# A recommendation-model kernel with indirect gathers: one more tile fetched row by row, a new split of the rows, and a new order of the last block and of the top layers

**Profile.** One profiled execution on the slowest core, in us unless ns is written; L12 is line 12 of the kernel. 1 busy time (PEld: TensorE's weight loads), 2 busy tenths in 40 slices (PEclk: granted clock), 3 DMA queues, 4 the chain that ended last, 5 costly groups with the idle time before them and its releaser, 6 DMA issues.

```text
span 523.1 us, 10721 instructions
## 1 busy us (share of the span) xinstructions
PE 375.1 (72%) x1888; PEld 315.2 (60%) x1888; DVE 283.8 (54%) x1141; ACT 88.8 (17%) x368; POOL 378.2 (72%) x406
## 2 busy tenths in 40 slices
PE   2667867767876767867767786775777767886775
PEld 1456756656765655756556675665666556675663
DVE  5156454656455366554556555466635556654474
ACT  1111121212111121121111112121111211112123
POOL 5777777777777777777777777777777777777740
PEclk9955766767576786776777776677856777566578
DMA  4222212222222222222222222222222222222210
GB/s 111 54 58 53 59 52 61 53 60 54 59 53 58 55 55 58 54 58 53 59 54 58 54 59 54 58 53 61 54 57 54 57 56 55 58 53 59 53 37 3
DMA packets 19885, 29.06 MB, mean 56 GB/s; under 512 B 10959, under 2 KB 13264, under 8 KB 19793
## 3 DMA queue, kind: packets, MB, share of 16 engines
q0 software_dynamic: 12800, 26.24, 20.1%
q1 hardware_dynamic: 4246, 1.67, 1.4%
q10 hardware_dynamic: 2760, 0.46, 0.5%
HBM read 28.31 MB, written 0.01 MB: 54 GB/s over the span
## 4 chain that ended last, share of the span: by engine, by line
POOL 49%; PE 20%; issue 19%; DMA 7%; DVE 5%; ACT 0%; POOLq 0%
POOL gathered L274 49%; PE p_wide L557 11%; DMA gathered<-in_emb,rows 7%; PE top_bank L611 5%; PE t_bank L542 2%; DVE dots L462 2%; DVE dots L469 2%; PE top_bank L624 0%; PE p_wide L591 0%; DVE dots L491 0%; DVE top L455 0%; PE top_bank L619 0%; DVE vecs L489 0%; PE t_bank L581 0%; DVE top L449 0%
## 5 line engine op out<-in xcount | busy, mean ns | idle before, releaser
L274 POOL DMA_INDIRECT gathered<-in_emb,rows x400 | 377.5, 944 | 124.8 <-issue 117.8
L462 DVE COPY dots<-p_wide 26x56 f32<-26x56 f32 x992 | 242.4, 244 | 218.2 <-PE p_wide L557 205.3
L557 PE MATMUL p_wide<-vecs 128*128 128x104 f32 x992 | 193.4, 375 | 0.6
L557 PEld LDWEIGHTS p_wide<-vecs 128*128 128x128 f32 x992 | 183.4, 285 | 6.0 <-issue 4.0
L542 PE MATMUL t_bank<-ident,gathered 128*128 128x128 f32 x389 | 113.6, 371 | 91.2 <-DMA gathered<-in_emb,rows 90.4
L294 ACT COPY vecs<-t_bank 128x494 f32<-128x494 f32 (+5 forms) x329 | 77.6, 300 | 391.8 <-PE t_bank L542 223.7
L542 PEld LDWEIGHTS t_bank<-ident,gathered 128*128 128x128 f32 x389 | 62.6, 178 | 135.2 <-DMA gathered<-in_emb,rows 121.3
L611 PE MATMUL top_bank<-dots,tw_pair 128*128 128x128 f32 x224 | 39.6, 349 | 2.7 <-DVE dots L469 2.7
L611 PEld LDWEIGHTS top_bank<-dots,tw_pair 128*128 128x128 f32 x224 | 38.9, 268 | 2.9 <-DVE dots L469 2.9
L624 PE MATMUL top_bank<-top,square_sb 128*1 128x128 f32 x32 | 8.6, 365 | 44.7 <-DVE top L455 44.7
L624 PEld LDWEIGHTS top_bank<-top,square_sb 128*1 128x1 f32 x32 | 1.4, 81 | 48.6 <-DVE top L455 48.6
(11 more groups left out here) (31 smaller groups left out, 53.4 us busy)
## 6 DMA issues: line engine op xcount, KB each, us to landing
direct<-in_emb SPq DMA_DIRECT2D x1172, 0.5 KB
direct<-in_emb ACTq DMA_DIRECT2D x876, 0.5 KB
gathered<-in_emb,rows POOLq DMA_INDIRECT x400, 2.9
tw_pair<-in_pair_weights SPq DMA_DIRECT2D x1, 448.0 KB, 4.5
square_sb<-in_square SPq DMA_DIRECT2D x1, 227.5 KB, 3.0
index_sb<-in_index SPq DMA_DIRECT2D x1, 195.0 KB, 3.1
direct_at<-direct_byte SPq DMA_DIRECT2D x9, 0.5 KB, 2.7
first_sb<-in_first SPq DMA_DIRECT2D x1, 117.0 KB
```

The lines of the kernel that those rows point to most:

```text
L274: nc.gpsimd.indirect_dma_start(gathered[:, par, k, :], None, table, bass.IndirectOffsetOnAxis(rows[:, b * GATHERS + k:b * GATHERS + k + 1] ...
L462: last = nc.vector.tensor_copy(to, at)
L557: last = nc.tensor.matmul(p_wide[m][:, cols:cols + QUADS * FIELDS], four.rearrange("p j f -> p (j f)"), four[:, :, 1:VECS], start=True, st ...
```

**Old kernel.**

| what | value |
|---|---|
| median of three runs | 525.25 us |
| the profiled execution's own time | 525.04 us |
| its span in the profile | 523.1 us |
| granted TensorE clock, mean | 0.713 |
| GpSimd busy | 378.2 us, 72% |
| TensorE matmul busy | 375.1 us, 72% |
| VectorE busy | 283.8 us, 54% |
| ScalarE busy (issues of DMAs not counted) | 88.8 us, 17% |
| one indirect gather | 944 ns busy, x400, 124.8 us idle before them |
| start of the last gather; of the last one of the first block of the last pair | 502.88 us; 489.14 us (at the 1.25 us from start to start that the timeline has) |
| row DMAs | SyncE 1172, ScalarE 876 |
| 12 row DMAs issued in a row by ScalarE | 3.90 us (at 488.39 us) |
| the last 140 row DMAs that the timeline joins on SyncE | 55.28 us, from 439.93 us |
| TensorE's waits for gathered tiles | 90.4 us in 114 waits, the longest 2.8 us |
| TensorE's waits at layer 3 for VectorE's second relu | 44.7 us in 16 waits |
| chain that ended last | GpSimd 49%, TensorE 20%, issue 19%, DMA 7%, VectorE 5% |

**Reference program.**

```python
# 2048 samples, 13 dense inputs, 26 sparse fields, tables of 12500 rows x 128 floats
h = relu(dense_x @ bw1 + bb1)                        # 13 -> 256
x_bottom = relu(h @ bw2 + bb2)                       # 256 -> 128
sparse_embs = emb_tables[field_idx, sparse_x]        # 53248 rows of 512 bytes
combined = concatenate([x_bottom[:, None, :], sparse_embs], axis=1)   # (2048, 27, 128)
interactions = einsum('bfd,bgd->bfg', combined, combined)
x_int = interactions[:, rows, cols]                  # upper triangle, 351 values
x_final = concatenate([x_bottom, x_int], axis=-1)
t = relu(x_final @ tw1 + tb1)                        # 479 -> 128
t = relu(t @ tw2 + tb2)                              # 128 -> 64
return sigmoid(t @ tw3 + tb3)                        # 64 -> 1
```

**Patch.** One more tile, tile 11 of the last block, is fetched row by row: SyncE fetches it in slices of 10 rows, one slice after its rows of each turn. In the other turns ScalarE fetches 64 rows of the tile instead of 56, and SyncE 64 instead of 72. 24 of SyncE's 92 rows of tile 12 of the last block are fetched early. SyncE's loop over the turns becomes straight code. The last block's chunks are 4, 2, 2, 2 (tiles 11 and 12), 1, 1, 1. Layer 2 of pair i-1 moves ahead of the second half of the products of pair i's first block, its relu likewise on VectorE, and layer 3 behind those products. The clearing of `dots` is split in two, the second half behind the first index arithmetic.

```diff
-SP_ROWS, SP_LOADS = 72, (24, 24, 24)
-ACT_LOADS = (28, 28)
-END_SP_ROWS, END_SP_LOADS = 92, (32, 32, 28)
+SLICE = 10
+SP_ROWS, SP_LOADS = 64, (32, 32)
+ACT_LOADS = (32, 32)
+END_SP_ROWS, EARLY_LOADS, END_SP_LOADS = 92, (24,), (24, 24, 20)
...
-    t_last = [(0, 4), (4, 6), (6, 8), (8, 10), (GATHERS - 1, GATHERS), (10, 11), (11, 12)]
+    t_last = [(0, 4), (4, 6), (6, 8), (GATHERS - 2, GATHERS), (8, 9), (9, 10), (10, 11)]
...
# SyncE
-            direct_rows(1, 0, "sp_second")
-            with sp.Fori(1, PAIRS // 2 - 1) as u:
-                direct_rows(2 * u, 1, "sp_loop", True)
-                direct_rows(2 * u + 1, 0, "sp_loop", True)
-            direct_rows(TURNS - 2, 1, "sp_last", True)
-            direct_rows(TURNS - 1, 2, "sp_end", False, END_SP_LOADS)
+            direct_rows(1, 0, "sp1")
+            direct_rows(TURNS - 1, 2, "sp_early", False, EARLY_LOADS)
+            for turn in range(2, TURNS - 1):
+                direct_rows(turn, (turn + 1) % 2, f"sp{turn}", True)
+                slice_rows(SLICE * (turn - 2), min(SLICE, P - SLICE * (turn - 2)))
+            direct_rows(TURNS - 1, 2, "sp_end", False, END_SP_LOADS, sum(EARLY_LOADS))
...
# GpSimd
-                fetched = (DIRECT, LAST) if i == PAIRS - 1 else (DIRECT,)
+                fetched = (DIRECT, LAST - 1, LAST) if i == PAIRS - 1 else (DIRECT,)
...
# ScalarE, a pair (rows issued between its copies)
-                    fetch(half, at[0:6])
+                    fetch(half, at[0:8])
                     vectors(2 * i, 0, 1)
-                    fetch(half, at[6:17])
+                    fetch(half, at[8:20])
                     vectors(2 * i, 0, 2)
-                    fetch(half, at[17:28])
+                    fetch(half, at[20:32])
...
-                    fetch(half, at[0:10])
+                    fetch(half, at[0:11])
...
-                    fetch(half, at[10:19])
+                    fetch(half, at[11:22])
...
-                    fetch(half, at[19:28])
+                    fetch(half, at[22:32])
...
# VectorE, a pair
                 products_kept(pd, 2 * i, 0, 0)
                 if not first:
                     relu1(i - 1)
+                    relu2(i - 1)
                 products_kept(pd, 2 * i, 0, 1)
-                if not first:
-                    relu2(i - 1)
...
-            nc.vector.memset(dots[:], 0.0).then_inc(s_dots_zero, 1)
+            nc.vector.memset(dots[:, 0], 0.0).then_inc(s_dots_zero, 1)
             dve.wait_ge(s_index0, 16)
             table_rows(0, 1, 1)
             table_rows(1, 2, 2)
             direct_addresses()
+            nc.vector.memset(dots[:, 1], 0.0).then_inc(s_dots_zero, 1)
...
# TensorE, a pair
+                if not first:
+                    layer2(i - 1, second)
                 products(2 * i, 0, 1, first)
                 if not first:
-                    layer2(i - 1, second)
+                    layer3(i - 1)
                 if last:
                     last_transposes(1)
-                    layer3(i - 1)
                     last_products(0, 0, 0, 4, end=True)
...
-                    last_products(3, 2, 9, 12, end=True)
+                    last_products(3, 3, 14, 16)
                     last_transposes(5)
-                    last_products(4, 3, 15, 16)
+                    last_products(4, 2, 9, 11)
+                    last_products(5, 2, 11, 12, end=True)
                     last_transposes(6)
-                    last_products(5, 3, 12, 13)
-                    last_products(6, 3, 13, 15, end=True)
+                    last_products(6, 3, 12, 14, end=True)
                 else:
                     hidden_layer(i + 1)
                     transposes(2 * i + 1, 1, 1, i, False)
-                    if not first:
-                        layer3(i - 1)
```

More of the change, by code:

```diff
@@ L77, in dlrm_kernel @@
     ACT_ROWS = P - SP_ROWS
-    assert sum(SP_LOADS) == SP_ROWS and sum(ACT_LOADS) == ACT_ROWS and PAIRS % 2 == 0
-    assert sum(END_SP_LOADS) == END_SP_ROWS and sum(END_ACT_LOADS) == P - END_SP_ROWS
+    assert sum(SP_LOADS) == SP_ROWS and sum(ACT_LOADS) == ACT_ROWS and SLICE * (TURNS - 3) >= P and PAIRS % 2 == 0
+    assert sum(EARLY_LOADS) + sum(END_SP_LOADS) == END_SP_ROWS and sum(END_ACT_LOADS) == P - END_SP_ROWS
     with ExitStack() as ctx:
@@ L95, in dlrm_kernel @@
         tw1_pair = sb("tw1_pair", [P, RUN, TOP1])
-        index_sb = sb("index_sb", [P, (1 + BLOCKS) * GATHERS + 2 * TURNS], I32)
+        index_sb = sb("index_sb", [P, (1 + BLOCKS) * GATHERS + 2 * (TURNS + 1)], I32)
         xT_sb = first_sb[:, 0:SAMPLES]
@@ L115, in dlrm_kernel @@
         rows = sb("rows", [P, BLOCKS * GATHERS], U32)
[L116 to L120, removed]
+        direct_wrap = sb("direct_wrap", [P, TURNS + 1])
+        direct_clip = sb("direct_clip", [P, TURNS + 1])
+        direct_row = sb("direct_row", [P, TURNS + 1])
+        direct_byte = sb("direct_byte", [P, TURNS + 1], I32)
+        direct_at = sb("direct_at", [1, TURNS + 1, P], I32)
         direct = sb("direct", [P, 3, EMB])
+        sliced = sb("sliced", [P, EMB])
         gathered = sb("gathered", [P, 2, GATHERS, EMB])
@@ L158, in dlrm_kernel @@
         s_direct_more = sem("s_direct_more")
+        s_sliced = sem("s_sliced")
         s_direct_sp = [sem(f"s_direct_sp{h}") for h in range(3)]
@@ L179, in dlrm_kernel @@
         table_bytes = emb.rearrange("f v d -> (f v d)").bitcast(U8)
-        IDX = GATHERS + 2 * TURNS
+        IDX = GATHERS + 2 * (TURNS + 1)
         HEAD = IDX + 2 * GATHERS
@@ L221, in _, with direct_rows @@
                 sp.dma_start(direct_at[:, 0, :], direct_byte[:, 0:1]).then_inc(s_direct_first, 16)
-            def direct_rows(turn, half, name, reuse=False, loads=SP_LOADS):
+            def direct_rows(turn, half, name, reuse=False, loads=SP_LOADS, r0=0):
                 if reuse:
@@ L227, in direct_rows @@
                     sp.nop(nofuse=True)
-                r0 = 0
                 for count in loads:
@@ L242, in _, with slice_rows @@
             with nc.allow_non_contiguous_dma("columns of 128 addresses become rows"):
-                for t in range(TURNS // 2, TURNS):
+                for t in range(TURNS // 2, TURNS + 1):
                     sp.dma_start(direct_at[:, t, :], direct_byte[:, t:t + 1]).then_inc(s_direct_more, 16)
             sp.wait_ge(s_direct_at, 16 * (TURNS // 2 - 1))
-            sp.wait_ge(s_direct_more, 16 * (TURNS // 2))
-            direct_rows(1, 0, "sp_second")
-            with sp.Fori(1, PAIRS // 2 - 1) as u:
-                direct_rows(2 * u, 1, "sp_loop", True)
-                direct_rows(2 * u + 1, 0, "sp_loop", True)
-            direct_rows(TURNS - 2, 1, "sp_last", True)
-            direct_rows(TURNS - 1, 2, "sp_end", False, END_SP_LOADS)
+            sp.wait_ge(s_direct_more, 16 * (TURNS // 2 + 1))
+            def slice_rows(r0, count):
+                with ExitStack() as held:
+                    regs = [held.enter_context(sp.register(f"slice{r0 + k}")) for k in range(count)]
+                    sp.load(regs, direct_at[:, TURNS, r0:r0 + count])
+                    for k in range(count):
+                        at = sp.snap(regs[k], donate=True, min_val=0, max_val=(FIELDS * VOCAB - 1) * ROW_BYTES)
+                        sp.dma_start(sliced[r0 + k:r0 + k + 1, :].bitcast(U8),
+                                     table_bytes[bass.ds(at, ROW_BYTES)].rearrange("(a n) -> a n", a=1)
+                                     ).then_inc(s_sliced, 16)
+            direct_rows(1, 0, "sp1")
[4 more added lines that the diff above has]
+            direct_rows(TURNS - 1, 2, "sp_end", False, END_SP_LOADS, sum(EARLY_LOADS))
             most = SAMPLES - PAIR
@@ L396, in _ @@
             act.wait_ge(s_direct_at, 16 * (TURNS // 2 - 1))
-            act.wait_ge(s_direct_more, 16 * (TURNS // 2))
+            act.wait_ge(s_direct_more, 16 * (TURNS // 2 + 1))
             with act.Fori(0, PAIRS // 2 - 1) as u:
@@ L418, in direct_addresses @@
             def direct_addresses():
-                idx = index_sb[:, GATHERS + TURNS:IDX]
+                idx = index_sb[:, GATHERS + TURNS + 1:IDX]
                 nc.vector.tensor_scalar(direct_wrap[:], idx, 0.0, float(VOCAB), ALU.is_lt,
@@ L427, in direct_addresses @@
                 nc.vector.scalar_tensor_tensor(out=direct_row[:], in0=direct_clip[:], scalar=0.0,
-                                               in1=index_sb[:, GATHERS:GATHERS + TURNS], op0=ALU.max,
+                                               in1=index_sb[:, GATHERS:GATHERS + TURNS + 1], op0=ALU.max,
                                                op1=ALU.add).then_inc(s_direct_math, 1)
@@ L495, in _ @@
             direct_addresses()
+            nc.vector.memset(dots[:, 1], 0.0).then_inc(s_dots_zero, 1)
             dve.wait_ge(s_square, 16)
             hidden_relu(0)
-            dve.wait_ge(s_dots_zero, 1)
+            dve.wait_ge(s_dots_zero, 2)
             dve.wait_ge(s_index, 16)
@@ L574, in last_transposes @@
                         at = direct[:, 1, :]
```

(7 more changed lines are left out.)

**Outcome.** New time over old: 0.9970, so close to no change.

| what | before | after |
|---|---|---|
| median, 18 runs of each | 525.26 us | 523.66 us |
| ratio, with its 95% interval | | 0.9970 (0.9963 to 0.9977) |
| the profiled execution's own time | 525.04 us | 523.73 us |
| its span | 523.1 us | 521.7 us |
| granted TensorE clock, mean | 0.713 | 0.793 |

What follows compares the result with a forecast made beforehand. The prediction took GpSimd's pace, a gather every 1.25 us, as the bound up to the last pair, then VectorE's copies. It summed 525.25 - 0.35 (start) - 0.8 (end) = 524.1 us, range 523.0 to 525.2 us.

Steps and rivals of the forecast that it cites:

- its term for the start: Start of the kernel: half of clearing `dots` moves behind the index arithmetic, so gathers start sooner; counted as 0.35 us less.
- The removed gather counts nothing: Last gather: saves its 1.25 us only if the end hung on it; VectorE copies without a gap from 506.97 us; counted nothing.
- the index must have landed, so I take 0.35 us: Start: gathers could start 0.75 us sooner, but the index must have landed first, so only 0.35 us was taken.
- The new order of the layers: VectorE's end: 16 copies start 2.2 us later, but 2.98 us of relu and idle time go; 0.8 us gained.
- 499.49 + 0.43 + 2.03: Last pair: first relu's end at 499.49 us, layer 2 0.43 us, products 2.03 us; 16 copies start near 502.05 us.
- the way to slower: ScalarE's 64 rows a pair delay copies of `vecs`, holding up gathers 0.15 us a pair: 526.5 us; slower by over 0.3%, 0.10.

**Why the prediction was right, and where a step of it missed.**

The prediction was 524.1 us, and the changed kernel takes 523.66 us, inside its range of 523.0 to 525.2 us. It gave the chance of more than 0.3% faster 0.33 and the same within 0.3% 0.57; the measured 0.30% lies on that line. That the forecast came within 0.5 us is in part luck: its term for the start was too small, and it left out what the clock takes back at the end, which goes the other way.

**The main cause.** The kernel is 1.6 us faster because GpSimd's row of gathers starts 0.9 us sooner and VectorE's last stretch of copies is 0.84 us shorter. With the clearing of `dots` split and layers 2 and 3 in their new order, and nothing else, the kernel before took 523.13 us beside 525.0 us, a ratio of 0.9967 (0.9955 to 0.9980): within that interval nothing is left for the rest of the change. In the two profiled executions, spans 523.1 and 521.7 us, the sum closes so: the first of VectorE's last copies start 0.76 us sooner, from there to the last copy's end it is 0.84 us less, and the last layers with what follows give back 0.20 us; -0.76 - 0.84 + 0.20 = -1.40 us.

**The removed gather counts nothing** (forecast, and right). The end hangs on VectorE's copies: in the changed kernel TensorE waits 5.41 us for the last of them before layer 1, and never for the last block's tiles. With one gather more on GpSimd, its tile unused, the kernel took 523.19 us beside 525.55 us (ratio 0.9960, 0.9946 to 0.9973), no slower than the change, where a cost of 1.25 us would have left 0.4 us of the gain.

**The start** (forecast 0.35 us): the step "the index must have landed, so I take 0.35 us" was mis-sized. The index was there in time: its DMA, issued at 0.76 us, took 1.8 us to land, and the arithmetic starts at 2.77 us instead of 3.68 us, without a wait for it. The first gather starts 0.91 us sooner. Of this, 0.75 us is the half of the clearing that moved away; the other 0.16 us is that the clearing itself starts sooner, at 2.02 to 2.05 us in the kernels with the split and at 2.21 us in those without, for a reason that no run shows. As each gather follows the other at 1.25 us, the gather that the end hangs on (tile 11 of the last pair's first block) is issued 0.84 us sooner, at 487.05 us. Alone on the kernel before, the split clearing brought 0.6 us (ratio 0.9990, 0.9980 to 0.9999). The Trainium skill, "DMA: Bandwidth & Descriptors", section "Anatomy of one DMA — SWDGE (gpsimd) path", gives a DMA of GpSimd's path about 2.0 us plus its bytes at 436 GB/s. For the index's 36.5 KB that would be an estimate of 2.1 us; this DMA was issued by SyncE and the trace has 1.8 us, which is near.

**The new order of the layers** (forecast 0.8 us): the mechanism and its size on VectorE were right, 0.84 us. (Its own terms, 499.49 + 0.43 + 2.03, give 501.95 us for the start of the 16 copies and not 502.05 us; the 0.1 us that it didn't name is there in the changed kernel, where the copies start 2.55 us after the first relu's end and not 2.46 us.) What the forecast left out was TensorE's clock. TensorE is done sooner, waits 5.4 us instead of 2.75 us for VectorE's last copy, and its granted clock is 0.50 (1.2 GHz) when layer 1 starts, where before it was 1.00 (2.4 GHz) until then; layer 1 takes 3.29 us instead of 2.92 us. The new order alone measured only 0.36 us (ratio 0.9995, 0.9986 to 1.0004), and in its trace the last layers, at 0.50 throughout, took 0.68 us longer than before. With 20 unused matmuls added in the wait, the clock stayed at 1.00 and layer 1 took 1.83 us; the order alone came to 523.04 us beside 525.3 us (ratio 0.9959, 0.9946 to 0.9973), and the changed kernel to 522.21 us (ratio 0.9939, 0.9925 to 0.9952). So the lower clock costs 1.5 us at the end of the changed kernel (5.09 us instead of 3.62 us from layer 1 to the last sigmoid), and most of that was lost before too (4.93 us), since there the clock fell within layer 1. The Trainium skill, "TensorE: Matmul & The Clock Gate", section "Why this matters for your kernels", warns of idle gaps between bursts of matmuls, after which the clock is back at its lower level. By that rule layer 1 starts at the lower level in the changed kernel, and the trace agrees: 0.50 after 5.4 us without a matmul.

**The rows moved to ScalarE** (feared as the way to slower): in the changed kernel they held up nothing. GpSimd's gathers keep their 1.25 us. But the median time from a gather's issue to its landing rose, from 2.9 us to 3.9 us. In the kernels with the old split it was 2.8 to 3.2 us, in those with the new one 3.6 us or more. I had not looked for that; the two parts that bring the gain, with the old split of the rows, took 523.13 us and were no slower than the whole change.

**What stays open.** The changed kernel with tile 11 gathered again and without SyncE's slices took 524.64 us beside 525.0 us, 1 us worse than the change, though a gather more costs nothing. That is also 1.5 us worse than the two parts that bring the gain (523.13 us), and it has both of them: so the rest of the change is nothing as a whole, but not shown to be nothing piece by piece. In its trace 0.63 us of it is lost before the gather that was added back, by a landing 0.4 us later and products at the lower clock, and about 0.5 us in the last layers at the lower clock. Whether leaving out the slices brings that about, and how, was not tried.

**What to carry to other kernels.**

An end that hangs on one engine's chain of copies isn't shortened by the removal of other work, but by taking the gap out of that chain. Look also at the start: what a serial engine waits for before its first instruction is paid at the end (here 0.84 of the 0.91 us were still there at the gather that the end hangs on). And when a bottleneck keeps TensorE waiting ahead of its last matmuls, ask at which clock they will run; a few matmuls without use in that wait, that end before the data come, gave 1.5 us here (20 of them; 32, which ran 1.6 us past that point, gave nothing that can be told from zero).

**What the runs showed of the hardware that I had not expected.**

- Full clock or lower clock made 1.5 us of the last 5: layer 1, 14 matmuls of 128x128 in float32, took 1.73 to 1.83 us at granted clock 1.00, and 3.35 us at 0.50.
- One gather's landing can move a whole run. Issued at 487.0 to 487.1 us, the same gather was transposed at 489.93 us in one kernel (2.9 us after) and at 492.24 us in another (5.2 us after), with no change in the code ahead of it; the second run's span was 523.8 us, the first one's 521.3 us.
- A 128x128 float32 matmul written once shows as two records of about 0.115 us each at granted clock 1.00 (20 added ones as 40 in 4.65 us, 32 as 64 in 7.33 us).
